# An audio tower of five layers on one core: the next round's head moved to earlier steps, with a third buffer for h and TensorE fillers beside the GELU

## The chip, the core and the metric

One NeuronCore of a Trainium2 chip runs the whole program. The core has a matrix engine (TensorE, PE in the rows; its weight loads are PEld), a vector engine (VectorE, DVE), a scalar engine for activations (ScalarE, ACT), a general engine (GpSimd, POOL) and a sync engine (SyncE, SP) that issues most DMAs. Each engine works through its own list of instructions in order; between engines only semaphores order the work. The metric is the device time of one execution in microseconds (us).

## The reference

The input is 16 sequences of 256 frames with 64 features. Five layers follow, each added to its input after the first:

1. a convolution over 5 frames to 128 features, ReLU and a norm over all tokens (252 tokens per sequence are left);
2. a differential-attention block: layernorm, 16 half heads of width 8 in 8 pairs, `attn[:, :, 0] - lam * attn[:, :, 1]`, an RMS norm per head, an output projection, a layernorm, a residual, then an MLP of 512 with GELU between two layernorms;
3. an attention of 8 heads of width 16 and a mixture of 64 experts with the two best per token;
4. a causal attention of 16 heads of width 32;
5. a second mixture of 16 experts.

The change touches layer 2 and the attention and routing of layer 3 only:

```
h = layernorm(a, n2_w, n2_b) + x_res
z = layernorm(h, mln1_w, mln1_b)
z = gelu(z @ mW1.T + mb1)
z = layernorm(z, mln2_w, mln2_b)
z = z @ mW2.T + mb2
return z + h
```

All of it is in float32.

## The kernel before

The kernel runs in phases: S (weights turned and folded), A (convolution), B (layers 2 and 3 up to the routing), C (the 64 experts), D (layer 4 and the routing of layer 5), E (the 16 experts). Phase B works in 8 rounds of two sequences, that is 504 tokens as 4 tiles of 126. A round has three parts:

- its **head**: the features of the round are turned to rows (`hT` to `psG` to `h`), normed (`u`), normed again (`nh_`), turned back to features (`xTh`) and projected to queries and keys;
- its **attention of layer 2** (32 steps, one per sequence and half head), its **chain** (the difference of the half heads, projection, residual, MLP with GELU) and its **attention of layer 3** (16 steps);
- its **tail**: projection, layernorm, the scores of the 64 experts, the two best, the rank of each token in its expert and the scatter of the rows to DRAM.

The rounds are crossed by hand. A slot `n` has an X part, the 32 attention steps of layer 2 of round `n`, and a Y part, the 16 attention steps of layer 3 of round `n - 1`. The slots -1 to 9 are run one after the other; slots 1 to 7 have both parts full. The text calls a step X0 to X31 or Y0 to Y15. Beside the steps of X stand the tail of round `n - 2`, the chain of round `n - 1` after the up-projection, the head of round `n + 1` and, on VectorE, the difference pieces of round `n`; beside the steps of Y stand the chain of round `n` up to the up-projection and the query and key projections of round `n + 1`. Slot 7 has no head beside it, since there is no round 8, and slot 1 no tail.

Each engine has the same loop over the steps, and a function `beside(m)` at the end of a step issues what the tables of numbers put at step `m`. `DOWN`, `SQUARES`, `HIDDEN`, `CHAIN_FM`, `CHAIN_Q`, `HEAD_T`, `HEAD_FM`, `TAIL_X2`, `TAIL_TOP` and `TAIL_RANK` (lines 648 to 652) are such steps. Nothing else sets the order: what an engine is given late in a step holds back all that stands behind it in its list.

One attention step runs through four engines. At step `m` TensorE computes the scores of step `m + 2` into one of three banks (`psS`, line 2025), turns the probabilities of step `m` (line 2042) and, at even steps, mixes the values of the two steps before (line 2073). VectorE takes the row maximum of the scores of step `m + 2` (`nmax`, line 1464); at every fourth step it divides a group of four heads (lines 1477 and 1481) and frees the bank `psT` by that. ScalarE takes the exponential (`prob`, line 1088) and copies the turned probabilities (`probT`, line 1101). So a maximum that comes late makes the exponential late and then the turn on TensorE.

GELU needs other activation tables than the exponential. At X7 ScalarE first evicts the fourth part of the up-projection (line 1128), loads the tables of GELU, computes GELU of 2016 columns in one instruction (line 1131) and loads the tables of the exponential again (line 1088); no exponential can run meanwhile.

The buffers that bind the order: `psG` is one PSUM bank used in turn by the tail (its turn, its projection, `x2`, the scores, the rank), the head (the turn of `hT`, the turn of `nh_`) and the query projections. `h` has two buffers, `u` two; the chain of round `n - 1` reads its `h` at X16 (`HIDDEN`, line 1655), POOL adds to the `h` of round `n` in slot `n`, and the head of round `n + 1` writes its own.

POOL does the reciprocal square roots (lines 807 and 809, and `norm_again` at 817 to 823), the second scaling (829), the squares of the MLP's norm (857 to 861), two bias adds (868 and 869) and the scatter DMAs (849), in the order of `x_of_slot` at its place in the code.

Of the kernel before, what the change touches and what calls it, by code (L numbers as in the profile page):

```python
# [100 lines left out]
def build_in(nc, T, out, ctx):  # L101
# [154 lines left out]
    xTh = sb("xTh", [P, PAIR])  # L256
    h_odd = sb("h_odd", [TOK, TILES, D])
    rows_of_hx = lambda i: hx_all[:, i * TILES * D:(i + 1) * TILES * D].rearrange("p (t d) -> p t d", t=TILES)
    h_of, u_of, nh_ = (h, h_odd), (u, rows_of_hx(ROUNDS - 2)), rows_of_hx(ROUNDS - 1)
    dn = sb("dn", [TOK, TILES, D + 1])  # L260
    sqm = sb("sqm", [TOK, TILES])
    with ExitStack() as phase_b:
# [385 lines left out]
    TAIL_X2, TAIL_TOP, TAIL_RANK = 8, 15, 18  # L648


    DOWN, SQUARES, HIDDEN, CHAIN_FM, CHAIN_Q = 10, 13, 16, 21, 24
    HEAD_T, HEAD_FM = 16, 22


    DIFFERENCE, PROJECTED, HEAD_V, UP_FM = 4, 6, 9, 12
# [114 lines left out]
    def _(pool):  # L770
# [92 lines left out]
        def x_of_slot(n):  # L863
            t, c, r, hd = n - 2, n - 1, n, n + 1
            if exists(t):
                rstd("B", t, 0, TILES, tl_mv[:, :, 1], tail_eps, tl_e[:, :], tail_rstd, tl_r[:, :], tail_aggr)
            if exists(r):
                g.tensor_tensor(u_of[r % 2][:, :, :], u_of[r % 2][:, :, :], bc(rowb["L0_attn_n2_b"][:, :], 1, [TOK, TILES, D]), ALU.add)
                g.tensor_tensor(h_of[r % 2][:, :, :], h_of[r % 2][:, :, :], bc(b2m[:, :], 1, [TOK, TILES, D]), ALU.add).then_inc(h_biased.sem, 1)
            if exists(c):  # L870
                squares(c)
                rstd("B", c, 0, TILES, mm2[:, :], down_e, ln_e[:, :], down_r, ln_r[:, :], down_var)
                norm("B", c, 2)
            if exists(hd):
                rstd("B", hd, 0, TILES, hd_mv[:, :, 1], hd_eps, hd_e[:, :], hd_rstd, hd_r[:, :], hd_aggr)
            if exists(c):
                norm_again(c, ln_mv, ln_r, (ln_rstd, 3), again_v, again_w, again_e, again_r, again_link, again_rstd)
                scaled_again(c, um_, again_r, n_, again_rstd, (ln_out, 3), again_out)
            if exists(hd):
                norm_again(hd, hd_mv, hd_r, (hd_rstd, 1), hd_again_v, hd_again_w, hd_again_e, hd_again_r, hd_again_link, hd_again_rstd)  # L880
                scaled_again(hd, u_of[hd % 2], hd_again_r, nh_, hd_again_rstd, (hd_out, 1), hd_again_out)
            if exists(r):
                piece_rstd(r, 0)
            if exists(t):
                scatter_rows(t)
            if exists(r):
                piece_rstd(r, 1)

        def y_of_slot(n):
            if exists(n):  # L890
                piece_rstd(n, 2)
                norm("B", n, 0)
                norm("B", n, 1)
                hold(pool, h_biased, "B", n, 1)
                g.tensor_tensor(h_of[n % 2][:, :, :], h_of[n % 2][:, :, :], u_of[n % 2][:, :, :], ALU.add)
# [394 lines left out]
    def _(dve):  # L1290
# [211 lines left out]

        def head_norms(i, m):

            hd, ud = h_of[i % 2], u_of[i % 2]
# [424 lines left out]
    def _(pe):  # L1930
# [204 lines left out]
        def tail_of_round(i, m):  # L2135
# [46 lines left out]
        def chain_after_up(i, m):  # L2182

            if m in (0, 2, 4, 6):
                c = m // 2
                if c == 0:
                    hold(pe, fm_ready, "B", i, 2)
                else:
                    hold(pe, up_act, "B", i, c)
                mmul(psS[3][:, 0:PAIR], w1m[:, c * P:(c + 1) * P], xTc[:, :], start=True, stop=True).then_inc(up_psum.sem, 1)  # L2190
            if m == DOWN or m == SQUARES:
                if m == DOWN:
                    hold(pe, gelu_out, "B", i, 1)
# [48 lines left out]

        def head_heads(i, m):
# [292 lines left out]
```

## Time and profile before

| | |
|---|---|
| median of 3 runs | 2541.19 us (2534.09 to 2545.22) |
| the profiled execution's own time | 2534.15 us |
| its span, first to last instruction | 2532.5 us |
| mean granted TensorE clock | 0.896 of full |
| TensorE busy / VectorE / ScalarE / GpSimd | 84% / 46% / 48% / 35% |
| slot 2 of phase B, first exponential of X to that of slot 3 | 379.2 to 512.3 us |
| slots 1 to 7 of phase B | 250.1 to 1163.4 us |

The profile is one execution. The granted clock is the share of the TensorE clock that the throttle let through; it has two levels here, 1.00 and 0.50, which are 2.4 and 1.2 GHz. A matmul's float32 record appears twice for one instruction of the program, once per pass, save for turns (one record each). In the timeline, a time in brackets is how long the engine had been idle before the row, and who ended that.

### The profile page before, as it was taken

How to read it: one execution, taken by the hardware profiler on the slowest of the kernel's cores; microseconds unless marked ns; L12 is line 12 of the kernel's file. 1: busy time of each engine (PE TensorE's matmuls, PEld its weight loads, DVE VectorE, ACT ScalarE, POOL GpSimd, SP SyncE). 2: the span in 40 equal slices, each digit the busy share in tenths (PEclk: the TensorE clock that was granted, in tenths of full speed). 3: DMA queues.
4: the chain of work that ended last, by engine and by line, in shares of the span. 5: the costliest groups of instructions: out<-in, count | busy, mean ns of one | idle time of the engine just before them, and what ended most of it. 6: DMA issues, size and time to landing. Idle time of an engine off the chain costs nothing.

```text
span 2532.5 us, 39510 instructions
## 1 busy us (share of the span) xinstructions
PE 2125.6 (84%) x13119; PEld 1551.0 (61%) x13119; DVE 1160.0 (46%) x3578; ACT 1218.7 (48%) x3136; POOL 876.9 (35%) x1008
## 2 busy tenths in 40 slices
PE   3877898988898989896679999599999999996772
PEld 2533545554554545454368888278888888895772
DVE  2435465656455656565411111145554455444554
ACT  0144666666656666664423333145554454552441
POOL 0002313223132323233111111455656654553573
PEclk9768898989878899988889999689999899997996
DMA  6387000000000000000045555100000000000775
GB/s 200 111 333 260 1 1 1 9 1 9 1 8 1 7 1 7 1 6 2 4 145 162 162 160 161 45 10 9 15 9 14 18 13 6 10 10 19 211 210 150
DMA packets 110986, 158.25 MB, mean 62 GB/s; under 512 B 24584, under 2 KB 72765, under 8 KB 105367
## 3 DMA queue, kind: packets, MB, share of 16 engines
q1 hardware_dynamic: 94978, 131.89, 16.6%
q0 software_dynamic: 15808, 23.83, 3.0%
q8 instruction: 109, 1.79, 0.3%
q14 instruction: 91, 0.74, 0.1%
HBM read 90.03 MB, written 71.85 MB: 64 GB/s over the span
## 4 chain that ended last, share of the span: by engine, by line
PE 67%; DVE 10%; issue 5%; DMA 5%; SPq 5%; POOL 4%; ACT 3%; DVEq 0%; POOLq 0%; ACTq 0%
PE psT L2042 11%; PE psS L2020 7%; PE psO L2073 7%; PE psO L2056 5%; PE psS L2025 4%; PE psS L2338 4%; PE psT L2349 4%; DMA arena<-in_L_ffn_b 2%; PE psS L2383 1%; PE psG L2222 1%; PE psS L2386 1%; PE psG L2257 1%; DVE nmax L1464 1%; PE psG L2254 1%; PE psG L2413 1%
## 5 line engine op out<-in xcount | busy, mean ns | idle before, releaser
L1101 ACT COPY probT<-psT 126x504 f32<-126x504 f32 (+2 forms) x896 | 361.0, 434 | 428.9 <-PE psT L2042 226.8
L1088 ACT ACTIVATE prob<-psS,nmax 126x252 f32<-126x252 f32 (+1 forms) x1280 | 511.0, 461 | 101.2 <-DVE nmax L1462 68.3
L2042 PE MATMUL psT<-ident,prob 126*126 126x126 f32 x2304 | 400.1, 295 | 97.0 <-ACT prob L1088 54.0
L1464 DVE TENSOR_REDUCE nmax<-psS 126x2 f32<-126x504 f32 x384 | 257.6, 678 | 371.7 <-PE psS L2025 370.3
L2042 PEld LDWEIGHTS psT<-ident,prob 126*126 126x126 f32 x2304 | 259.3, 149 | 190.8 <-ACT prob L1088 101.9
L2025 PEld LDWEIGHTS psS<-ks,qs 24*126 24x126 f32 (+1 forms) x768 | 116.2, 198 | 152.5 <-issue 122.6
L2056 PE MATMUL psO<-arena,probT 126*126 126x33 f32 x1536 | 194.8, 265 | 0.3
L2025 PE MATMUL psS<-ks,qs 24*126 24x252 f32 (+1 forms) x768 | 194.0, 347 | 0.0
L2056 PEld LDWEIGHTS psO<-arena,probT 126*126 126x126 f32 x1536 | 192.5, 193 | 1.2 <-ACT probT L1101 1.1
L1461 DVE TENSOR_REDUCE nmax<-psS 126x1 f32<-126x126 f32 x256 | 73.5, 287 | 250.3 <-PE psS L2028 248.6
L965 POOL TENSOR_SCALAR k_head<-kT,head_rows 128x252 f32<-128x252 f32 x128 | 118.2, 924 | 143.8 <-PE psS L2028 130.9
L965 POOL TENSOR_SCALAR k_head<-y_all,head_rows 128x252 f32<-128x252 f32 x128 | 117.5, 919 | 123.9 <-PE psS L2028 122.1
L2073 PE MATMUL psO<-probT,v 126*17 126x252 f32 x1024 | 157.3, 436 | 0.8 <-ACT probT L1101 0.8
L1721 DVE COPY arena<-psT 126x256 f32<-126x256 f32 x64 | 27.1, 424 | 257.4 <-PE psT L2349 257.4
L908 POOL DMA_DIRECT2D slot_y<-arena x64 | 48.4, 756 | 275.7 <-DVE arena L1721 264.2
L2338 PE MATMUL psS<-arena 128*128 128x252 f32 x512 | 138.2, 414 | 0.0
L2020 PE MATMUL psS<-k_head,qT 128*126 128x126 f32 (+1 forms) x512 | 128.2, 361 | 1.0 <-DVE arena L1779 1.0
L2020 PE MATMUL psS<-k_head,y_all 128*126 128x126 f32 (+1 forms) x512 | 125.9, 356 | 0.0
L2338 PEld LDWEIGHTS psS<-arena 128*128 128x128 f32 x512 | 125.2, 327 | 0.6
L1214 ACT ACTIVATE qT<-psS,b1t 128x252 f32<-128x252 f32 x128 | 53.1, 466 | 128.5 <-PE psS L2338 127.2
L2028 PE MATMUL psS<-causal_h,ident_h 126*126 126x126 bf16 x512 | 114.8, 224 | 0.0
L1462 DVE TENSOR_REDUCE nmax<-psS 126x1 f32<-126x252 f32 x256 | 104.6, 409 | 0.1
(408 smaller groups left out, 3862.6 us busy)
## 6 DMA issues: line engine op xcount, KB each, us to landing
slot<-arena SPq DMA_DIRECT2D x34, 1023.8 KB
arena<-in_L_ffn_w SPq DMA_DIRECT2D x128, 256.0 KB
arena<-both_w SPq DMA_DIRECT2D x78, 256.0 KB
slot_x<-arena SPq DMA_DIRECT2D x8, 1008.0 KB
arena<-slot_x SPq DMA_DIRECT2D x64, 126.0 KB
slot_y<-arena POOLq DMA_DIRECT2D x64, 126.0 KB, 3.7
arena<-slot SPq DMA_DIRECT2D x78, 65.0 KB
both_w<-in_L_ffn_w SPq DMA_DIRECT2D x2, 2048.0 KB
```

Source lines behind the costliest of these rows:

```text
L965: g.tensor_scalar(k_head[m % 4][:, :], k_of[i % 2][:, n // 4, b * SEQ:(b + 1) * SEQ], head_rows[:, n % 4:n % 4 + 1], None, ALU.mult).then_ ...
L1088: last = a.activation(prob[m % 2][:, t, 0:keys], psS[m % S_RING][0:TOK, t * 256:t * 256 + keys], ACT.Exp, bias=nmax[:, m % 4, t:t + 1])
L1101: return nc.scalar.copy(dst, src) if eng is act else nc.vector.tensor_copy(dst, src)
L1462: v.tensor_reduce(nmax[:, m % 4, 1:2], s[0:TOK, 256:256 + SEQ], AX.X, ALU.max, negate=True).then_inc(maxed.sem, 1)
L1464: v.tensor_reduce(nmax[:, m % 4, :], s[0:TOK, :].rearrange("p (t k) -> p t k", t=2)[:, :, 0:SEQ], AX.X, ALU.max, negate=True).then_inc(max ...
L2020: last = mmul(bank[0:TOK, at:at + keys], q[:, g, tile(2 * b + t)], k_head[m % 4][:, 0:keys], start=True, stop=False)
L2025: last = mmul(bank[0:TOK, at:at + keys], q[j:j + 3 * hd, g, tile(2 * b + t)], k[j:j + 3 * hd, g, b * SEQ:(b + 1) * SEQ], start=True, stop= ...
L2028: last = mmul(bank[0:TOK, at + t * TOK:at + (t + 1) * TOK], ident_h[0:TOK, 0:TOK], causal_h[:, :], start=False, stop=True)
L2042: last = nc.tensor.transpose(psT[m % 2][0:TOK, c * SEQ + t * TOK:c * SEQ + (t + 1) * TOK], prob[m % 2][:, t, c * TOK:(c + 1) * TOK], ident ...
L2056: last = mmul(psO[0:TOK, at:at + vd + 1], probT[m % 2][:, c * SEQ + t * TOK:c * SEQ + (t + 1) * TOK], v_of(2 * b + c, n // heads_a_value), ...
L2073: last = mmul(psO[j:j + vd + 1, 0:SEQ], v_of(2 * b + c, n // heads_a_value), probT[k % 2][:, c * SEQ:(c + 1) * SEQ], start=c == 0, stop=c ...
L2338: last = mmul(psS[2 * p + half][:, (c % 2) * 256:(c % 2) * 256 + CAP], we1[s % N].rearrange("p (f c) -> p c f", c=NC_F)[:, c, :], xeT[p][: ...
```

## The change

The head of the next round moves: the turn of `hT` on TensorE from X16 to X6, its eviction and statistics on VectorE from X17 to X7, the activation that makes `hT` on ScalarE from X13 to X3, the norm on VectorE from X19 to X10, the turn back to features from X22 to X16 and its eviction on ScalarE from X23 to X17. `h` gets a third buffer, since the new head is now written before the chain of the round before last has read its own. The waits that guard `psG` and the buffers move with it. On VectorE the first difference piece moves from X19 to X22, and the statistics of the hidden rows from X16 to X17. On POOL the head's root comes before the squares, and the head's second norm before the chain's. At X7 TensorE gets 16 matmuls (`WARM_GELU`) whose result is not used, behind a wait for the last eviction of the up-projection.

The core of the diff:

```
-    h_of, u_of, nh_ = (h, h_odd), (u, rows_of_hx(ROUNDS - 2)), rows_of_hx(ROUNDS - 1)
+    h_third = sb("h_third", [TOK, TILES, D])
+    h_of, u_of, nh_ = (h, h_odd, h_third), (u, rows_of_hx(ROUNDS - 2)), rows_of_hx(ROUNDS - 1)
+    WARM_GELU = 16
-    HEAD_T, HEAD_FM = 16, 22
+    HEAD_T, HEAD_FM = 6, 16
...
# POOL, x_of_slot
-            if exists(c):
-                squares(c)
-                rstd("B", c, 0, TILES, mm2[:, :], down_e, ln_e[:, :], down_r, ln_r[:, :], down_var)
-                norm("B", c, 2)
             if exists(hd):
                 rstd("B", hd, 0, TILES, hd_mv[:, :, 1], hd_eps, hd_e[:, :], hd_rstd, hd_r[:, :], hd_aggr)
             if exists(c):
-                norm_again(c, ...)
-                scaled_again(c, ...)
+                squares(c)
             if exists(hd):
                 norm_again(hd, ...)
                 scaled_again(hd, ...)
+            if exists(c):
+                rstd("B", c, ...)
+                norm("B", c, 2)
+                norm_again(c, ...)
+                scaled_again(c, ...)
...
# VectorE
-            if m == HEAD_T + 3:
+            if m == HEAD_T + 4:
                 norm_apply("B", i, 0, tiles(hd), ud, hd_rstd, hd_out, hd_mv, hd_r)
-            if m == 19:
+            if m == 22:
                 piece_of_difference(i, 0)
+            if m == HIDDEN + 1:
                 norm_stats("B", i, 2, tiles(hm_))
...
# TensorE
+            if m == 7:
+                hold(pe, up_act, "B", i, NC_F)
+                for _ in range(WARM_GELU):
+                    mmul(psS[3][:, 0:P], ident[:, :], w1m[:, 0:P], start=True, stop=True)
-                    elif exists(i + 2):
-                        hold(pe, hd_fm_ready, "B", i + 2, 1)
                     elif exists(i - 1):
                         hold(pe, slots_ready, "B", i - 1, 1)
             if m == HEAD_T:
-                    hold(pe, top_diff, "B", i - 3, 1)
+                    hold(pe, tail_aggr, "B", i - 3, 1)
             if m == HEAD_FM:
                 hold(pe, hd_again_out, "B", i, 1)
+                    hold(pe, top_diff, "B", i - 3, 1)
```

On TensorE, from the last up-projection of a slot (`psS<-xTc,w1m`, X6) to the turn of `x2` (`psG<-ident,x`, X9), the kernel before has these rows; `psS<-ks,qs` are scores, `psT<-ident,prob` the turn and `psO<-probT,v` the mix:

```order
L2190 MATMUL psS<-xTc,w1m 128x504
L2025 MATMUL psS<-ks,qs 126x252 x2
L2042 MATMUL psT<-ident,prob 126x126 x4
L2025 MATMUL psS<-ks,qs 126x252 x2
L2042 MATMUL psT<-ident,prob 126x126 x4
L2073 MATMUL psO<-probT,v 17x252 x4
L2025 MATMUL psS<-ks,qs 126x252 x2
L2042 MATMUL psT<-ident,prob 126x126 x4
L2082 MATMUL psT<-ident,k_head 126x128 x2
L1997 MATMUL psG<-ident,x 128x126 x4
```

and the changed kernel these:

```order
L2195 MATMUL psS<-xTc,w1m 128x504
L2246 MATMUL psG<-ident,hT 126x128 x4
L2028 MATMUL psS<-ks,qs 126x252 x2
L2045 MATMUL psT<-ident,prob 126x126 x4
L2199 MATMUL psS<-w1m,ident 128x128 x16
L2028 MATMUL psS<-ks,qs 126x252 x2
L2045 MATMUL psT<-ident,prob 126x126 x4
L2076 MATMUL psO<-probT,v 17x252 x4
L2028 MATMUL psS<-ks,qs 126x252 x2
L2045 MATMUL psT<-ident,prob 126x126 x4
L2085 MATMUL psT<-ident,k_head 126x128 x2
L2000 MATMUL psG<-ident,x 128x126 x4
```

The head's turn of `hT` stands at X6 now, and the 16 fillers stand between the turn of X7 and the scores that X8 issues.

On VectorE, from the hidden rows (`hm_`, X16) on, the kernel before has:

```order
L1655 SCALAR_TENSOR_TENSOR hm_<-dn,ln_r,h_odd 126x128 x4
L1412 BN_STATS ln_st<-hm_ 126x6 x4
L1416 BN_AGGR ln_mv<-ln_st 126x2 x4
L1464 TENSOR_REDUCE nmax<-psS 126x2
L1477 RECIPROCAL rden<-psT 126x8
L1481 TENSOR_TENSOR o_all<-psT,rden 126x4x2x16
L1508 COPY h_odd<-psG 126x512
L1412 BN_STATS hd_st<-h_odd 126x6 x4
L1416 BN_AGGR hd_mv<-hd_st 126x2 x4
L1464 TENSOR_REDUCE nmax<-psS 126x2
```

and the changed kernel, from the same place:

```order
L1657 SCALAR_TENSOR_TENSOR hm_<-dn,ln_r,h_odd 126x128 x4
L1466 TENSOR_REDUCE nmax<-psS 126x2
L1479 RECIPROCAL rden<-psT 126x8
L1483 TENSOR_TENSOR o_all<-psT,rden 126x4x2x16
L1414 BN_STATS ln_st<-hm_ 126x6 x4
L1418 BN_AGGR ln_mv<-ln_st 126x2 x4
L1466 TENSOR_REDUCE nmax<-psS 126x2
```

The maximum of step 19 and the division of a group of heads (X17) stand ahead of the hidden rows' statistics, and the head's copy and statistics are gone from here.

At X7 of the changed kernel VectorE has the head between the two maxima, ahead of the second half of `x2` (`x<-x,tl_r`, X8):

```order
L1466 TENSOR_REDUCE nmax<-psS 126x2
L1510 COPY h<-psG 126x512
L1414 BN_STATS hd_st<-h 126x6 x4
L1418 BN_AGGR hd_mv<-hd_st 126x2 x4
L1466 TENSOR_REDUCE nmax<-psS 126x2
L1544 SCALAR_TENSOR_TENSOR x<-x,tl_r,r_L_ffn_ln_b 126x128 x4
```

Before, both maxima stood next to each other there; the second one waits for the scores that TensorE now issues behind the fillers.

## Rows read from the trace of the kernel before

**Rows 1.** Page, busy time, share of the span and instructions of each engine:

```profile
PE 2125.6 (84%) x13119; PEld 1551.0 (61%) x13119; DVE 1160.0 (46%) x3578; ACT 1218.7 (48%) x3136; POOL 876.9 (35%) x1008
```

**Rows 2.** Timeline, slot 2 at X7: start, length, engine, line, idle before:

```profile
397.37 1.28 ACT L1131 ACT_TABLE_LOAD   x1
...
398.67 1.88 ACT L1131 ACTIVATE gamma_e<-arena 128x2016 f32<-128x2016 f32 x1
...
400.57 1.28 ACT L1088 ACT_TABLE_LOAD   x1
...
402.75 1.10 PE L2042 MATMUL psT<-ident,prob 126*126 126x126 f32 x4 [4.69 <-ACT prob L1088]
```

**Rows 3.** Windows: stretch, its us, busy us of PE PEld DVE ACT POOL, PEclk:

```profile
400.20:413.80 13.60, 11.05 (x46) 6.97 (x47) 2.94 (x7) 7.63 (x16) 7.26 (x4) 0.50 0.01 2
```

**Rows 4.** Windows, X8 to X12 of slots 2 and 6, sum of slots 1 to 7:

```profile
401.90:415.30 13.40, 12.55 (x56) 8.24 (x56) 2.46 (x5) 6.24 (x16) 5.99 (x4) 0.55 0.01 2
...
938.60:948.60 10.00, 9.11 (x57) 5.89 (x57) 2.65 (x5) 6.21 (x16) 6.02 (x4) 0.78 0.00 0
...
sum 88.60, PE 82.36 PEld 53.33 DVE 16.81 ACT 43.31 POOL 42.21; mean PE 11.77 PEld 7.62 DVE 2.40 ACT 6.19 POOL 6.03
```

**Rows 5.** Timeline, VectorE in slot 2: the head, and the first difference piece:

```profile
432.32 0.68 DVE L1508 COPY h_odd<-psG 126x512 f32<-126x512 f32 x1
...
433.04 0.87 DVE L1412 BATCH_NORM_STATS2 hd_st<-h_odd 126x6 f32<-126x128 f32 x4
...
433.94 0.38 DVE L1416 BATCH_NORM_AGGREGATE hd_mv<-hd_st 126x2 f32<-126x6 f32 x4
...
437.75 1.72 DVE L1423 TENSOR_SCALAR hx_all<-h_odd,hd_mv,hd_r 126x128 f32<-126x128 f32 x4
...
439.51 0.61 DVE L1599 SCALAR_TENSOR_TENSOR oc<-o_all,neg_lam 126x128 f32<-126x128 f32 x2
```

**Rows 6.** Timeline, TensorE at X18 and X22 of slot 2, X18 of slot 7:

```profile
432.56 0.62 PE L2042 MATMUL psT<-ident,prob 126*126 126x126 f32 x4 [2.56 <-DVE o_all L1481]
...
444.05 0.62 PE L2042 MATMUL psT<-ident,prob 126*126 126x126 f32 x4 [3.69 <-DVE o_all L1481]
...
1095.61 0.62 PE L2042 MATMUL psT<-ident,prob 126*126 126x126 f32 x4 [2.88 <-DVE o_all L1481]
```

**Rows 7.** Windows, X16 to X26 of slots 1, 3, 7, sum of slots 1 to 7:

```profile
295.70:321.60 25.90, 22.30 (x128) 13.55 (x127) 16.56 (x52) 15.88 (x37) 12.16 (x18) 0.87 0.00 1
...
558.40:586.30 27.90, 21.56 (x142) 13.11 (x141) 22.12 (x80) 15.95 (x38) 14.46 (x21) 0.94 0.02 5
...
1088.30:1114.70 26.40, 23.42 (x134) 14.43 (x134) 18.38 (x67) 15.16 (x37) 10.74 (x14) 0.81 0.01 4
...
sum 199.40, PE 172.38 PEld 106.11 DVE 145.20 ACT 111.04 POOL 99.24; mean PE 24.63 PEld 15.16 DVE 20.74 ACT 15.86 POOL 14.18
```

**Rows 8.** Timeline, eight matmuls of 129 columns at either clock level:

```profile
420.04 1.94 PE L2199 MATMUL psS<-w2m,gamma_e 128*126 128x129 f32 x16
...
1178.43 3.67 PE L2199 MATMUL psS<-w2m,gamma_e 128*126 128x129 f32 x16 [1.48 <-ACT gamma_e L1131]
```

**Rows 9.** Timeline, slot 2: exponential and turn of X4; hT at X13:

```profile
387.66 0.82 ACT L1088 ACTIVATE prob<-psS,nmax 126x252 f32<-126x252 f32 x2
...
388.54 0.65 PE L2042 MATMUL psT<-ident,prob 126*126 126x126 f32 x4
...
418.78 0.82 ACT L1110 ACTIVATE hT<-y_all,bn_c,bn_s 128x504 f32<-128x504 f32 x1
```

**Rows 10.** Timeline, POOL and VectorE beside each other in slot 2; x2 in slot 8:

```profile
398.48 1.26 POOL L869 TENSOR_TENSOR h<-h,b2m 126x512 f32<-126x512 f32 x1
...
398.70 1.98 DVE L1542 SCALAR_TENSOR_TENSOR x<-x,tl_r,r_L_ffn_ln_b 126x128 f32<-126x128 f32 x4
...
400.63 3.69 POOL L857 TENSOR_TENSOR arena<-gamma_e 128x1008 f32<-128x1008 f32 x2 [0.89 <-ACT gamma_e L1131]
...
1175.10 1.14 DVE L1542 SCALAR_TENSOR_TENSOR x<-x,tl_r,r_L_ffn_ln_b 126x128 f32<-126x128 f32 x4 [0.23 <-POOL tl_r L809]
```

More of the change, by code:

```diff
@@ L868, in x_of_slot @@
                 g.tensor_tensor(u_of[r % 2][:, :, :], u_of[r % 2][:, :, :], bc(rowb["L0_attn_n2_b"][:, :], 1, [TOK, TILES, D]), ALU.add)
-                g.tensor_tensor(h_of[r % 2][:, :, :], h_of[r % 2][:, :, :], bc(b2m[:, :], 1, [TOK, TILES, D]), ALU.add).then_inc(h_biased.sem, 1)
-            if exists(c):
-                squares(c)
-                rstd("B", c, 0, TILES, mm2[:, :], down_e, ln_e[:, :], down_r, ln_r[:, :], down_var)
-                norm("B", c, 2)
+                g.tensor_tensor(h_of[r % 3][:, :, :], h_of[r % 3][:, :, :], bc(b2m[:, :], 1, [TOK, TILES, D]), ALU.add).then_inc(h_biased.sem, 1)
             if exists(hd):
@@ L876, in x_of_slot @@
             if exists(c):
-                norm_again(c, ln_mv, ln_r, (ln_rstd, 3), again_v, again_w, again_e, again_r, again_link, again_rstd)
-                scaled_again(c, um_, again_r, n_, again_rstd, (ln_out, 3), again_out)
+                squares(c)
             if exists(hd):
@@ L881, in x_of_slot @@
                 scaled_again(hd, u_of[hd % 2], hd_again_r, nh_, hd_again_rstd, (hd_out, 1), hd_again_out)
+            if exists(c):
+                rstd("B", c, 0, TILES, mm2[:, :], down_e, ln_e[:, :], down_r, ln_r[:, :], down_var)
+                norm("B", c, 2)
+                norm_again(c, ln_mv, ln_r, (ln_rstd, 3), again_v, again_w, again_e, again_r, again_link, again_rstd)
+                scaled_again(c, um_, again_r, n_, again_rstd, (ln_out, 3), again_out)
             if exists(r):
@@ L894, in y_of_slot @@
                 hold(pool, h_biased, "B", n, 1)
-                g.tensor_tensor(h_of[n % 2][:, :, :], h_of[n % 2][:, :, :], u_of[n % 2][:, :, :], ALU.add)
+                g.tensor_tensor(h_of[n % 3][:, :, :], h_of[n % 3][:, :, :], u_of[n % 2][:, :, :], ALU.add)
         pool.wait_ge(cleared.sem, 16 * CLEARS)
@@ L1503, in head_norms @@
         def head_norms(i, m):
-            hd, ud = h_of[i % 2], u_of[i % 2]
+            hd, ud = h_of[i % 3], u_of[i % 2]
             if m == HEAD_T + 1:
@@ L1654, in chain_after_up @@
                 for t in range(TILES):
-                    last = v.scalar_tensor_tensor(hm_[:, t, :], dn[:, t, 0:D], ln_r[:, t:t + 1], h_of[i % 2][:, t, :], ALU.mult, ALU.add)
+                    last = v.scalar_tensor_tensor(hm_[:, t, :], dn[:, t, 0:D], ln_r[:, t:t + 1], h_of[i % 3][:, t, :], ALU.mult, ALU.add)
                 link(last)
+            if m == HIDDEN + 1:
                 norm_stats("B", i, 2, tiles(hm_))
@@ L2146, in tail_of_round @@
                 hold(pe, x2_ready, "B", i, 1)
+                if exists(i + 3):
+                    hold(pe, h_ready, "B", i + 3, 1)
                 turn_to_features("B", i, x2, tail_fm_psum)
@@ L2156, in tail_of_round @@
                 if exists(i + 3):
-                    hold(pe, h_ready, "B", i + 3, 1)
+                    hold(pe, hd_fm_ready, "B", i + 3, 1)
                 for t in range(TILES):
@@ L2217, in chain_after_up @@
                         hold(pe, qs1_ready, "B", i, group)
-                    elif exists(i + 2):
-                        hold(pe, hd_fm_ready, "B", i + 2, 1)
                     elif exists(i - 1):
                         hold(pe, slots_ready, "B", i - 1, 1)
+                    else:
+                        hold(pe, hd_fm_ready, "B", i + 2, 1)
                     mmul(psG[:, 0:PAIR], wq1[:, group, :], xTc[:, :], start=True, stop=True).then_inc(q1_psum.sem, 1)
@@ L2240, in head_norms @@
                 hold(pe, hd_again_out, "B", i, 1)
+                hold(pe, h_ready, "B", i, 1)
+                if exists(i - 3):
+                    hold(pe, top_diff, "B", i - 3, 1)
                 turn_to_features("B", i, nh_, hd_fm_psum)
```

## The prediction

> **What bounds the kernel now.** I read the page first: TensorE is busy 84% of the span, no other engine half of it [rows 1]. The change touches phase B alone, so I read slots 1 to 7 there, which hold the seven GELUs that stand beside attention, and in them two stretches where TensorE loses time.
>
> The first is the GELU at X7. ScalarE loads tables from 397.37, runs GELU from 398.67 and loads tables again until 401.85; TensorE's next turn has waited 4.69 us when it starts at 402.75 [rows 2]. Then the granted clock stands at 0.50, 1.2 GHz, from 400.2 to 413.8 [rows 3]: TensorE had hardly any work in the gap before the fall, and runs the following steps slowly. From the exponential of X8 to that of X12 slot 2 takes 13.4 us at a mean clock of 0.55; slot 6, at 0.78, takes 10.0; all seven take 88.6 [rows 4].
>
> The second is X16 to X26, 199.4 us in the seven slots [rows 7]. There VectorE is late. At X18 TensorE waits 2.56 us, at X22 3.69 us, each time for a division on VectorE that frees the bank of the turns [rows 6]. Ahead of these divisions stand, in VectorE's list, the statistics of the hidden rows (1.25 us, as the head's in rows 5: 0.87 and 0.38), the head's copy and statistics (0.68 + 0.87 + 0.38 = 1.93 us), its norm (1.72 us) and the first difference piece (from 439.51 to some 441.4, about 1.9 us) [rows 5]. Slot 7 has no head beside it and still waits 2.88 us at X18 [rows 6]: there the statistics of the hidden rows alone are enough. Slot 3, at a clock of 0.94, takes 27.9 us; slot 7, with one wait and a clock of 0.81, takes 26.4 [rows 7].
>
> **The change part by part.** All terms are against the profiled execution's own 2534.15 us (span 2532.5 and 1.65 around it), which is 7.0 under the median of 2541.19.
>
> *Fillers.* Eight matmuls of 129 columns take 1.94 us at full clock and 3.67 at half [rows 8], so sixteen of 128 take about 3.9. The four turns of hT, now at X6, add 0.65 (as the four in rows 9). Together 4.55 us in a gap of 4.69; with two semaphores and the scores that now come behind them, I count the next turn 0.3 us late, 7 x 0.3 = +2.1. In slot 8, without attention, the down-projection waits for GELU and then runs at half clock (the 3.67 of rows 8); fillers push it back by about 1.4 and the clock gives about that back: 0.
>
> *Clock after GELU.* If TensorE works through the gap, X8 to X12 run at 2.4 GHz. The floor is TensorE's own work: 13.4 x 0.55 = 7.4 us in slot 2, 10.0 x 0.78 = 7.8 in slot 6; the ceiling is slot 6's 10.0. I take 9.2, nearer to slot 6, because exponentials, copies and GELU's aftermath on ScalarE don't scale with that clock: 7 x 9.2 = 64.4 against 88.6, -24.2 (-36.8 by the floor, -18.6 by the ceiling).
>
> *hT at X3.* Its activation takes 0.82 us [rows 9]. At X3 ScalarE has it ahead of the exponential of X4, which starts at 387.66, and the turn of X4 follows at 388.54 as soon as that is done [rows 9]. There is no slack, and X4 to X7 are dense, so GELU starts later: 6 slots with a head x 0.8 = +4.8 (between 0 and that). At X13, where it leaves, the next turn waits for TensorE's own down-projection; nothing comes back.
>
> *Head on VectorE at X7 and X10.* The 1.93 us at X7 lie in the GELU gap, where VectorE waits for scores. But the maximum of X8 now waits for scores behind the fillers, and x2's second half stands behind that maximum: I work it out to run from about 403.8 instead of 398.70, and the turn of x2 at X9 wants it at about 406.5. Alone it takes 1.14 us (slot 8), beside POOL's bias add 1.98 [rows 10]: it began at 398.70 and could go on when the add ended at 399.74. POOL's squares (3.69 us from 400.63, 1.85 each) [rows 10] now start after the head's root, near 402, and lie where x2 lies. Bounds: x2 in time (0), or behind one instruction of squares and then the sum of squares, about 2.5 us late in six slots (+15). I take 0.3 in each, +2.0, since VectorE got through at the first end of an instruction in rows 10.
> By the Trainium skill (SBUF — State Buffer, section "SBUF: two separate sides") VectorE with two SBUF inputs and GpSimd share a port pair that whichever starts first holds for its whole instruction. Rows 10 agree with it. The page doesn't say who is next when both queue; if POOL is, the rule gives the +15.
>
> *X16 to X26.* The copy, statistics and norm leave, 1.93 + 1.72 us of VectorE; the difference piece goes to X22, behind the division of X21, with light steps after it; the maximum and the division of X17 come ahead of the hidden rows' statistics, 1.25 us sooner. So the wait at X22 goes (3.69), that at X18 falls to about 1.3 (2.56 - 1.25). Slot 3, if its waits are those of slot 2, would fall from 27.9 to 27.9 - 3.7 - 1.2 = 23.0 [rows 6, 7]. Where the clock still falls after the smaller wait, slot 7 is the pattern: 26.4 - 1.2, and 0.6 for the four turns of the head that slot 7 has not: 25.8. The norm of the hidden rows at X18 has one step less for POOL's root behind it, but three small instructions of the tail stand between. The wait for the tail's slots ahead of the first query projection (X24) ends a step earlier on VectorE: no cost. The difference piece's late root on POOL still precedes the scatter that waits for the slots at X23: 0. Late next is VectorE itself: what stays from X14 to X18 is about 2.4 us a step, near TensorE's pace. I take 24.3, the middle of 23.0 and 25.8, for slots 2 to 6, which had 199.4 - 26.4 - 25.9 (slot 1) = 147.1 [rows 7]: 5 x 24.3 = 121.5, -25.6. Slots 1 and 7 have half the burden: -2.4 each. Together -30.4 (-8 if the clock and the wait at X18 stay as in slot 7, -40 if all run at 2.4 GHz).
>
> Sum: +2.1 - 24.2 + 4.8 + 2.0 - 30.4 = -45.7, so 2488.5 for an execution like the profiled one, and 2495.5 from the median. Falls of the clock are what makes runs differ, and fewer are left; I say 2492.
>
> **The rivals.**
> 1. *The clock falls at X18 all the same.* For it: 2.88 us of waiting were enough in slot 7; against it, 1.3 are left. Then the head gives 8 to 10 us and GELU 15: 2515.
> 2. *All falls go.* GELU by the floor (-36.8 + 2.1 + 4.8 = -29.9) and X16 to X26 by -40: -70, 2464. For it: slot 3 ran at 0.94 with such waits still there [rows 7]; against it, slot 7 fell after a single one.
> 3. *x2 becomes the wait*, behind POOL's squares: 13 us more, about 2507.
> 4. *Slower: the fillers outlast the gap.* If the clock is at half when they run, they take 16 x 3.67 / 8 = 7.3 us and end 3.3 us late in seven slots, +23; with hT's +4.8 and nothing gained, 2534 + 28, or about 2569 from the median. It decides from 0.25 us for one filler ((4.69 - 0.65) / 16) where no clock is won. Against it: the clock is full up to 400.2.
> 5. *The time comes back*: TensorE reaches X26 sooner but waits there for the roots behind POOL's scatter, or the chain of Y takes it: within 0.5%, about 2538.
>
> **How the numbers follow.** My forecast 0.50 (its own range 2472 to 2514), rival 1 0.16, rival 2 0.14, rival 3 0.08, rival 4 0.07, rival 5 0.05. The 80% range is 2456 to 2532: it takes in rivals 1 to 3 and leaves out rivals 4 and 5 and a little below rival 2. Half a percent, about what this measurement can tell from no change, is 12.7 us: faster means under 2528.5. All of the forecast, rivals 2 and 3 and two thirds of rival 1 lie there: 0.82; the same 0.11; slower 0.07.
>
> **What would show it.** In the changed kernel: a clock of 1.00 through X8 to X12 and 9 to 10 us there; the first turn after GELU at once behind the fillers, within half a microsecond of the exponential's end; the turn of X22 without a wait, that of X18 with less than 2 us; X16 to X26 near 24. Fillers of 0.46 us, a turn of x2 waiting for VectorE by microseconds, or a clock of 0.50 from X18 on would make the prediction wrong.

## The result and the profile after

The changed kernel takes 2500.99 us (median of 4 runs, 2494.56 to 2502.54) against 2537.64 us (4 runs, the three of the table and a fourth of 2531.34) of the kernel before on the same chip: 0.984 of its time, with a 95% interval of 0.981 to 0.988. The forecast was 2492, in a range of 2456 to 2532. Direction and size are right, but two terms of the sum are wrong by 31 and 21 us in opposite directions, so the size is partly luck.

The profiled execution took 2502.54 us (span 2500.8, mean granted clock 0.913). Its timeline at X7 of slot 2, with the same columns as [rows 2, 10]:

```profile
385.34 1.28 ACT L1133 ACT_TABLE_LOAD   x1
...
385.87 3.74 PE L2199 MATMUL psS<-w1m,ident 128*128 128x128 f32 x32
...
386.63 1.88 ACT L1133 ACTIVATE gamma_e<-arena 128x2016 f32<-128x2016 f32 x1
...
388.53 1.28 ACT L1090 ACT_TABLE_LOAD   x1
389.50 3.74 POOL L859 TENSOR_TENSOR arena<-gamma_e 128x1008 f32<-128x1008 f32 x2
...
390.67 6.43 DVE L1544 SCALAR_TENSOR_TENSOR x<-x,tl_r,r_L_ffn_ln_b 126x128 f32<-126x128 f32 x4
...
390.71 0.65 PE L2045 MATMUL psT<-ident,prob 126*126 126x126 f32 x4 [0.68 <-ACT prob L1090]
...
393.32 2.31 POOL L861 TENSOR_TENSOR arena<-arena 128x1008 f32<-128x1008 f32 x1
...
395.71 1.25 POOL L863 TENSOR_TENSOR arena<-arena 128x504 f32<-128x504 f32 x1
...
397.16 1.10 PE L2000 MATMUL psG<-ident,x 126*128 126x126 f32 x4 [3.35 <-DVE x L1544]
...
397.85 0.83 ACT L1090 ACTIVATE prob<-psS,nmax 126x252 f32<-126x252 f32 x2 [3.40 <-DVE nmax L1466]
```

The fillers do what they were put there for: 3.74 us at full clock from 385.87 (32 records, two for each of the 16), in the gap where ScalarE loads tables, runs GELU and loads tables. The next turn starts at 390.71 after 0.68 us of idle, where it was 4.69. But VectorE's `x2` now starts at 390.67, after POOL's squares have begun at 389.50, and takes 6.43 us where it took 1.98 [rows 10]; the turn of `x2` on TensorE waits 3.35 us for it, and the maximum queued behind `x2` makes the exponential wait 3.40. VectorE alone, from the maximum of X8 on, operation by operation:

```profile
390.07 0.68 DVE L1466 TENSOR_REDUCE nmax<-psS 126x2 f32<-126x504 f32 x1 [1.91 <-PE psS L2028]
390.67 0.84 DVE L1544 SCALAR_TENSOR_TENSOR x<-x,tl_r,r_L_ffn_ln_b 126x128 f32<-126x128 f32 x1
...
391.44 1.95 DVE L1544 SCALAR_TENSOR_TENSOR x<-x,tl_r,r_L_ffn_ln_b 126x128 f32<-126x128 f32 x1
...
393.31 2.47 DVE L1544 SCALAR_TENSOR_TENSOR x<-x,tl_r,r_L_ffn_ln_b 126x128 f32<-126x128 f32 x1
...
395.70 1.40 DVE L1544 SCALAR_TENSOR_TENSOR x<-x,tl_r,r_L_ffn_ln_b 126x128 f32<-126x128 f32 x1
```

Each of the four operations of `x2` ends about 0.15 us behind the end of one of POOL's four instructions (at 391.4, 393.2, 395.6 and 397.0). At the end of TensorE's wait the clock falls, as it fell behind GELU [rows 3], but later and for a shorter time (window: stretch, its us, busy us by engine, granted clock):

```profile
397.10:403.90 6.80, 6.74 (x28) 4.54 (x29) 3.39 (x9) 1.91 (x4) 2.52 (x5) 0.50 0.00 0
```

X8 to X12 in slots 1, 2 and 6 and the sum of slots 1 to 7, beside [rows 4]:

```profile
271.80:280.30 8.50, 7.45 (x54) 4.82 (x52) 4.95 (x9) 5.61 (x14) 8.11 (x8) 1.00 0.01 2
389.80:405.10 15.30, 11.20 (x58) 7.22 (x57) 10.42 (x14) 6.26 (x16) 9.66 (x9) 0.78 0.00 1
...
900.00:914.50 14.50, 10.40 (x58) 6.42 (x56) 10.43 (x14) 6.24 (x15) 9.63 (x9) 0.76 0.01 1
...
sum 97.10, PE 72.16 PEld 45.79 DVE 65.81 ACT 43.15 POOL 62.41; mean PE 10.31 PEld 6.54 DVE 9.40 ACT 6.16 POOL 8.91
```

Slot 1 has no tail and so no `x2`: 8.5 us at full clock. The others take 14 to 15 us, and the sum is 97.1 where it was 88.6. X16 to X26 in slots 1, 3 and 7 and the sum, beside [rows 7], and TensorE's one wait in slot 3, beside [rows 6]:

```profile
289.60:308.90 19.30, 18.62 (x124) 11.18 (x123) 13.31 (x39) 15.23 (x37) 8.18 (x11) 1.00 0.00 1
...
545.00:566.00 21.00, 19.49 (x138) 12.15 (x138) 18.44 (x67) 15.84 (x39) 8.49 (x12) 1.00 0.01 2
...
1050.00:1072.40 22.40, 20.51 (x134) 12.26 (x133) 18.42 (x67) 15.07 (x38) 8.51 (x12) 0.92 0.00 1
sum 147.80, PE 137.69 PEld 84.43 DVE 123.59 ACT 109.12 POOL 59.02; mean PE 19.67 PEld 12.06 DVE 17.66 ACT 15.59 POOL 8.43
```

```profile
551.16 0.62 PE L2045 MATMUL psT<-ident,prob 126*126 126x126 f32 x4 [1.41 <-DVE o_all L1483]
```

There the sum falls from 199.4 to 147.8. The wait at X22 is gone, that at X18 is 1.41 us, and five slots (1 and 3 to 6) run at 1.00 throughout.

By first exponentials of the steps, all in us and summed over slots 1 to 7:

| stretch | before | after | difference | forecast |
|---|---|---|---|---|
| X0 to X7 (hT) | 106.3 | 108.0 | +1.7 | +4.8 |
| X7 to X8 (fillers) | 56.1 | 56.1 | 0.0 | +2.1 |
| X8 to X12 (clock, x2) | 88.5 | 97.1 | +8.6 | -24.2 + 2.0 |
| X12 to X16 | 69.1 | 69.1 | 0.0 | 0 |
| X16 to X26 | 199.4 | 147.9 | -51.5 | -30.4 |
| X26 to the slot's end, slot 8 up to its first exponential | 443.8 | 440.7 | -3.1 | 0 |
| sum | | | -44.3 | -45.7 |

The two profiled executions differ by 31.6 us only, mostly because phase D, whose code is the same in both, took 9.6 us longer in the second. From its first scores to its last, before and after:

```profile
1655.50:2296.00 640.50, 617.55 (x4607) 543.53 (x4608) 318.10 (x1139) 332.75 (x1093) 369.52 (x401) 0.96 0.04 11
```

```profile
1613.60:2263.70 650.10, 626.84 (x4606) 551.01 (x4607) 318.18 (x1139) 332.57 (x1093) 369.77 (x401) 0.95 0.04 11
```

Over all the profiled executions of this study this stretch takes 640 to 651 us, and it follows no edit. It is scatter between executions and no part of the change; the medians (-36.7) stand between.

### The profile page after: what moved, and what is told of

Same layout as the page of the kernel before. It is cut to its first block, busy times and chain, and to the rows that moved or that the text cites. A ratio compares the mean times of both kernels' runs of the same rounds, so it can differ in the third digit from the quotient of the medians.

```text
span 2500.8 us, 40042 instructions
## 1 busy us (share of the span) xinstructions
PE 2119.6 (85%) x13375; PEld 1561.4 (62%) x13375; DVE 1184.2 (47%) x3578; ACT 1216.9 (49%) x3136; POOL 877.3 (35%) x1008
## 4 chain that ended last, share of the span: by engine, by line
PE 67%; DVE 10%; issue 5%; SPq 5%; DMA 5%; POOL 5%; ACT 3%; DVEq 0%; POOLq 0%; ACTq 0%
PE psT L2045 11%; PE psS L2023 7%; PE psO L2076 6%; PE psO L2059 5%; PE psS L2028 4%; PE psS L2350 4%; PE psT L2361 4%; DMA arena<-in_L_ffn_b 2%; POOL slot L956 2%; PE psS L2395 2%; PE psG L2266 1%; PE psG L2269 1%; DVE x L1544 1%; PE psS L2398 1%; PE psG L2425 1%
## 5 line engine op out<-in xcount | busy, mean ns | idle before, releaser
L2045 PE MATMUL psT<-ident,prob 126*126 126x126 f32 x2304 | 386.8, 288 | 55.1 <-ACT prob L1090 29.9
L2045 PEld LDWEIGHTS psT<-ident,prob 126*126 126x126 f32 x2304 | 250.7, 145 | 146.7 <-ACT prob L1090 69.4
L2028 PEld LDWEIGHTS psS<-ks,qs 24*126 24x126 f32 (+1 forms) x768 | 109.9, 188 | 141.6 <-issue 105.4
L2028 PE MATMUL psS<-ks,qs 24*126 24x252 f32 (+1 forms) x768 | 185.0, 334 | 0.0
L2076 PE MATMUL psO<-probT,v 126*17 126x252 f32 x1024 | 141.2, 400 | 0.8 <-ACT probT L1103 0.8
```

The costliest lines, as they stand in the source:

```text
L2028: last = mmul(bank[0:TOK, at:at + keys], q[j:j + 3 * hd, g, tile(2 * b + t)], k[j:j + 3 * hd, g, b * SEQ:(b + 1) * SEQ], start=True, stop= ...
L2045: last = nc.tensor.transpose(psT[m % 2][0:TOK, c * SEQ + t * TOK:c * SEQ + (t + 1) * TOK], prob[m % 2][:, t, c * TOK:(c + 1) * TOK], ident ...
L2076: last = mmul(psO[j:j + vd + 1, 0:SEQ], v_of(2 * b + c, n // heads_a_value), probT[k % 2][:, c * SEQ:(c + 1) * SEQ], start=c == 0, stop=c ...
```

## The experiments

Theory after the result: (a) the fillers hold the clock through GELU, but they push the maximum of X8, and with it `x2`, under POOL's squares; VectorE then gets one of `x2`'s four operations in per POOL instruction, and the wait causes a new fall of the clock; (b) the gain at X16 to X26 comes from the head that left and the two VectorE pieces that moved. Rival to (a): the head's work at X7 makes `x2` late, or the fillers only shift where the clock falls. Rival to (b): one of the two parts does it alone.

**Without the fillers.** The changed kernel minus

```
-            if m == 7:
-                hold(pe, up_act, "B", i, NC_F)
-                for _ in range(WARM_GELU): mmul(psS[3]...)
```

> The changed kernel without the 16 fillers and the wait ahead of them. Theory: in the changed kernel the four x2 instructions on VectorE (X8) take 6.43 us because the maximum ahead of them waits for scores behind the fillers, so that they fall beside POOL's squares and get in only between two POOL instructions; TensorE then waits 3.35 us at X9 and the clock falls there instead of behind the GELU. Without fillers x2 starts about 1.5 us sooner and mostly ahead of the squares: x2 under 4.5 us, a wait at X9 under 1 us, X8 to X12 at half clock, 12 to 13.4 us a slot (14.3 to 15.3 with fillers), and 5 to 14 us less in all, about 2491. Rival: the fillers earn what they should and x2 is late because of the head's 1.93 us on VectorE at X7; then x2 stays at 6 us, the clock falls behind the GELU and again, X8 to X12 goes to 16 us or more, and the time rises by 8 us or more, to 2509.

Measured: 2510.88 us, 0.986 of before (0.983 to 0.989): not to be told from the changed kernel's 0.984, and not the 2491 expected. X8 to X12 sums to 91.1 us, 6.0 less than with fillers, but X16 to X26 to 163.8, 15.9 more. The timeline at X7 to X9 of slot 2:

```profile
395.16 1.13 DVE L1544 SCALAR_TENSOR_TENSOR x<-x,tl_r,r_L_ffn_ln_b 126x128 f32<-126x128 f32 x4
396.02 3.82 POOL L859 TENSOR_TENSOR arena<-gamma_e 128x1008 f32<-128x1008 f32 x2
...
397.23 1.10 PE L2045 MATMUL psT<-ident,prob 126*126 126x126 f32 x4 [4.25 <-ACT prob L1090]
```

Without fillers the turn waits 4.25 us again. But `x2` takes 1.13 us and three of its four operations are done when POOL's squares begin, though the head is at X7 as in the changed kernel. So it isn't the head that makes `x2` late: the time of the rival (2509) came, its mechanism did not. At X8 to X12 `x2` took back what the fillers gave behind GELU.

**The fillers alone.** The kernel before with the fillers and nothing else.

> The kernel before with the 16 fillers alone. Theory (x2 pushed behind the squares by the fillers): slots 2 to 7 look like slot 7 of the changed kernel, which has no head: X8 to X12 14.3 us against 12.7 before, +1.7 in six slots, and slot 1, which has no x2, falls from 11.8 to 8.6: +7 us, about 2545. X16 to X26 as before. Rival (the fillers keep the clock at 2.4 GHz and x2's lateness needs the head): X8 to X12 falls by 3 us in seven slots, about 2517.

Measured: 2537.24 us, 0.997 (0.995 to 0.999), not the rise to 2545 that was expected. The profiled execution took 2561.65, 24 us more than the median, so its sums (88.6 at X8 to X12, 216.0 at X16 to X26) are read with care. Slot 3, where the head is still at X16:

```profile
539.04 1.92 POOL L858 TENSOR_TENSOR arena<-gamma_e 128x1008 f32<-128x1008 f32 x1
539.16 5.67 DVE L1543 SCALAR_TENSOR_TENSOR x<-x,tl_r,r_L_ffn_ln_b 126x128 f32<-126x128 f32 x3
...
541.04 2.32 POOL L860 TENSOR_TENSOR arena<-arena 128x1008 f32<-128x1008 f32 x1
...
543.44 1.25 POOL L862 TENSOR_TENSOR arena<-arena 128x504 f32<-128x504 f32 x1
...
544.89 0.65 PE L1998 MATMUL psG<-ident,x 126*128 126x126 f32 x4 [2.44 <-DVE x L1543]
```

`x2` has three of its four operations in 5.67 us, one behind each POOL instruction, and its turn waits 2.44 us. So the fillers alone put `x2` under the squares, and X8 to X12 takes the 88.6 us that it took before: gain and loss cancel.

**The squares behind x2.** The changed kernel with one wait more on POOL:

```
             if exists(c):
+                if exists(t):
+                    hold(pool, x2_ready, "B", t, 1)
                 squares(c)
```

> The changed kernel, with one wait more on POOL: its squares wait for x2. Theory: x2 takes 1.2 to 1.5 us, TensorE does not wait at X9, the clock stays at 1.00, and X8 to X12 falls to that of slot 1 in the changed kernel (8.6 us, no x2 there) or up to 9.5: 5 us in six slots, about 2468. Rival 1: the squares end 2.5 us later and the sum of squares at X13 waits for them, so that 2 us a slot come back: about 2482. Rival 2 (the clock falls at X10 whatever x2 does): no change, 2500.

Measured: 2470.76 us, 0.971 (0.968 to 0.974), 30 us under the changed kernel. Slot 2 at X8, then X8 to X12 of slot 2 and the sum:

```profile
393.02 1.13 DVE L1546 SCALAR_TENSOR_TENSOR x<-x,tl_r,r_L_ffn_ln_b 126x128 f32<-126x128 f32 x4
...
394.24 3.69 POOL L859 TENSOR_TENSOR arena<-gamma_e 128x1008 f32<-128x1008 f32 x2 [2.35 <-DVE x L1546]
```

```profile
392.20:400.80 8.60, 7.85 (x58) 5.25 (x56) 6.98 (x12) 6.12 (x15) 6.41 (x4) 1.00 0.00 1
...
sum 60.60, PE 54.76 PEld 36.37 DVE 44.73 ACT 42.73 POOL 47.30; mean PE 7.82 PEld 5.20 DVE 6.39 ACT 6.10 POOL 6.76
```

`x2` takes 1.13 us, the squares begin behind it, the clock stays at 1.00, and all seven slots take 8.6 to 8.7: 60.6 instead of 97.1. X12 to X16 stays at 69.1, so nothing comes back there (rival 1). This confirms (a), within 3 us of the expected time.

**x2 ahead of the maximum.** Cured from the other side, by order on VectorE: the second half of `x2` stands at X7.

```
-            if m == TAIL_X2:
+            if m == TAIL_X2 - 1:
                 hold(dve, tail_rstd, "B", i, 1)
```

> The changed kernel with the second half of x2 on VectorE at X7, ahead of the head's copy and of the maximum that waits behind the fillers; POOL's order is that of the changed kernel. Theory (x2 is late only because it meets the squares, and it meets them because it stands behind that maximum): x2 is done before the squares begin, the turn of x2 at X9 waits for nothing, X8 to X12 about 8.7 us a slot instead of 14 to 15, the fall of the clock at X10 goes, about 2471 us. Rival (x2 now meets the two bias adds of POOL and holds back the head's copy, the head's root and the turn of x2, which wants the copy done): x2 takes about 2 us, the maximum of X8 late by up to 1 us in six slots, 2478; if the squares still meet it, no change from 2501.

Measured: 2464.19 us (2457.32 to 2476.27), 0.964 (0.962 to 0.966). X8 to X12 sums to 60.4, and the timeline of slot 2 has

```profile
387.26 2.29 DVE L1544 SCALAR_TENSOR_TENSOR x<-x,tl_r,r_L_ffn_ln_b 126x128 f32<-126x128 f32 x4
387.55 1.33 POOL L871 TENSOR_TENSOR h_third<-h_third,b2m 126x512 f32<-126x512 f32 x1
...
392.93 3.69 POOL L859 TENSOR_TENSOR arena<-gamma_e 128x1008 f32<-128x1008 f32 x2
```

`x2` meets the second bias add and takes 2.29 us, but inside the gap, long before the squares. Two cures with nothing in common but that `x2` and the squares no longer overlap give the same X8 to X12. That of the two the second has the lower time (0.964 against 0.971) is not explained by X8 to X12 and stays open.

**The squares in halves.** If VectorE is let in once per POOL instruction, shorter instructions must let it through sooner.

```
-            for c in (0, 2):
-                g.tensor_tensor(raw[:, c:c + 2, :], big[:, c:c + 2, :], big[:, c:c + 2, :], ALU.mult)
+            for c in range(NC_F):
+                last = g.tensor_tensor(raw[:, c, :], big[:, c, :], big[:, c, :], ALU.mult)
```

and the first sum likewise in two.

> The changed kernel with POOL's three large instructions of the squares cut into halves (four products of 504 columns instead of two of 1008, two sums of 504 instead of one of 1008); nothing else moves. Theory (POOL holds what both engines need for a whole instruction and VectorE gets in with one of its own after each): the four instructions of x2 need four ends of half the length, about 4.0 us instead of 6.43; the turn of x2 waits about 1 us instead of 3.35, X8 to X12 at least 2.4 us shorter in slots 2 to 7, 2486 us or, where the fall of the clock at X10 goes too, about 2474. Rival (VectorE is held for as long as POOL's squares last, however they are cut): x2 ends where it did, about 6.4 us, 2501.

Measured, slot 2:

```profile
389.39 4.07 POOL L859 TENSOR_TENSOR arena<-gamma_e 128x504 f32<-128x504 f32 x4
...
390.56 4.38 DVE L1547 SCALAR_TENSOR_TENSOR x<-x,tl_r,r_L_ffn_ln_b 126x128 f32<-126x128 f32 x4
...
393.55 1.25 POOL L863 TENSOR_TENSOR arena<-arena 128x504 f32<-128x504 f32 x1
...
395.00 0.65 PE L2003 MATMUL psG<-ident,x 126*128 126x126 f32 x4 [1.30 <-DVE x L1547]
```

`x2` takes 4.38 us instead of 6.43 and its turn waits 1.30 instead of 3.35, as expected: the price goes by POOL's instructions, not by its work. X8 to X12 sums to 80.4, 16.7 less. The time is 2496.79 us, 0.977 (0.972 to 0.983), an interval that still meets the changed kernel's: most of this came back at X16 to X26 (165.5 against 147.8), where the clock fell in slots 2, 3, 5 and 7. The mechanism is confirmed by the durations, the expected 2486 missed.

**Do the fillers pay once x2 is cured?** The kernel with the squares behind `x2`, without the fillers.

> The kernel of the run with the squares behind x2, without the 16 fillers and their wait. Theory (with x2 on time the fillers keep the clock at 1.00 behind GELU): the clock falls behind GELU again, X8 to X12 about 12.6 us a slot instead of 8.65 (sum 88 instead of 60.5), a later fall at X16 to X26 returns in part, about 2503 us. Rival (the fillers only shift where the clock falls, as the run without them seemed to show, where X8 to X12 was 6 us shorter without them): within 8 us of 2471.

Measured: 2512.87 us, 0.985 (0.983 to 0.987), against 0.971 with them. X8 to X12, slot 2 and the sum:

```profile
393.10:406.60 13.50, 12.63 (x56) 8.37 (x56) 4.26 (x9) 6.22 (x15) 10.32 (x9) 0.55 0.01 2
...
sum 93.00, PE 86.93 PEld 57.81 DVE 26.89 ACT 43.34 POOL 66.87; mean PE 12.42 PEld 8.26 DVE 3.84 ACT 6.19 POOL 9.55
```

The fillers are worth 32 us at X8 to X12, and 1.4% of the time, where nothing eats their gain; beside an `x2` under the squares no worth of theirs can be told (0.984 with, 0.986 without). The rival falls.

**The two VectorE pieces back.** The changed kernel with the statistics of the hidden rows at X16 and the first difference piece at X19 again.

```
-            if m == 22:
+            if m == 19:
                 piece_of_difference(i, 0)
-            if m == HIDDEN + 1:
                 norm_stats("B", i, 2, tiles(hm_))
```

> The changed kernel with VectorE's two other pieces where they were: the statistics of the hidden rows at X16, the first difference piece at X19. Theory: the statistics ahead of the division of X17 bring back 1.3 us of waiting at X18 in seven slots, the difference piece at X19 some 1 us at X20 to X22, and the clock falls in some of the slots; X16 to X26 goes from 21.1 to 23.5 us, +17, about 2518. Rival (the head alone loaded VectorE too much, the pieces had slack): within 5 us of the changed kernel's 2501.

Measured: 2527.53 us, 0.992 (0.990 to 0.995). TensorE's wait at X18 of slot 4, its window X16 to X26 and the sum:

```profile
692.41 0.62 PE L2044 MATMUL psT<-ident,prob 126*126 126x126 f32 x4 [2.56 <-DVE o_all L1483]
```

```profile
685.10:711.50 26.40, 23.81 (x138) 15.06 (x138) 18.40 (x67) 15.82 (x38) 10.74 (x14) 0.81 0.02 4
...
sum 177.80, PE 159.81 PEld 98.62 DVE 123.78 ACT 109.32 POOL 72.45; mean PE 22.83 PEld 14.09 DVE 17.68 ACT 15.62 POOL 10.35
```

The wait at X18 is 2.56 us again, and the clock falls at it or just behind it in five of the seven slots; slot 6 waits 2.60 us and stays at 1.00. No wait of over 1 us is left at X22 in any slot, slot 6 at full clock among them, although the difference piece is back at X19. The sum rises by 30 us, not by the 17 expected. The rival (2501) falls; the two pieces were not tried one by one.

**The head back.** The counterpart: the kernel before with the fillers and the two moved pieces, the head at X13 to X23.

> The kernel before with the fillers and the two VectorE pieces moved (first difference piece at X22, statistics of the hidden rows at X17); the head stays at X13 to X23. Against it stand the changed kernel (147.9 us at X16 to X26 in slots 1 to 7), the same with the two pieces back (177.7) and the fillers alone (216.1). If head and pieces add up, X16 to X26 is about 216 - 30 = 186 and the time about 2527 us. If the pieces are what counts, about 155 and 2496. If the head is what counts, about 210 and 2550. The wait at X22 should stay where the head is at X17 to X19, that at X18 should be near 1.3 us.

Measured: 2540.29 us (2523.45 to 2542.33), 0.994 (0.990 to 0.997). TensorE's waits in slot 2, windows of slots 2 and 4, and the sum:

```profile
435.53 1.00 PE L2044 MATMUL psT<-ident,prob 126*126 126x126 f32 x4 [1.40 <-DVE o_all L1482]
...
446.24 1.07 PE L2044 MATMUL psT<-ident,prob 126*126 126x126 f32 x4 [1.28 <-DVE o_all L1482]
```

```profile
429.40:455.30 25.90, 23.12 (x143) 13.74 (x143) 22.00 (x80) 16.04 (x39) 14.00 (x20) 0.87 0.01 3
...
689.70:719.80 30.10, 25.89 (x142) 15.39 (x141) 21.91 (x80) 15.83 (x39) 17.12 (x23) 0.77 0.03 8
...
sum 184.50, PE 163.59 PEld 98.47 DVE 144.18 ACT 110.29 POOL 97.97; mean PE 23.37 PEld 14.07 DVE 20.60 ACT 15.76 POOL 13.99
```

The wait at X18 falls to 1.40 and that at X22 to 1.28 (not kept at 3.69, as I had expected), yet VectorE is busy 22 us of 26 there and the clock still falls. So the wait of 3.69 us at X22 needed both, the head and the difference piece at X19: it is gone without the head (the run before this one) and down to 1.28 with the pieces moved. In these four kernels with fillers X16 to X26 takes 216.0 (neither), 184.5 (pieces), 177.8 (head, with POOL's order and the third buffer) and 147.8 (both). In the traces the two add up, some 30 to 38 us each. The medians say less for each alone: 0.997, 0.994, 0.992 and 0.984; by them the two together gain more than the sum; the first trace, 24 us over its median, may be one reason why the traces say otherwise. How far they add is left open; that neither does it alone is shown.

**hT's activation at X1.** On top of the squares behind `x2`: `if m == HEAD_T - 5` in place of `HEAD_T - 3`.

> The kernel of the run with the squares behind x2, and hT's activation on ScalarE at X1 instead of X3. Theory (hT stands on the path at X3, where it made the step 5.04 us instead of 4.35): X3 back to 4.35 in slots 2 to 6, X0 to X7 of these slots 0.7 us shorter each, about 2467 us against 2470.8. Rival (ScalarE is as much on the path at X1): X1 longer by the same 0.7, no change, 2471.

Measured: 2469.49 us, 0.968 (0.966 to 0.970): no difference that can be told. X0 to X7 of slot 2 in the kernel without this edit, then of slots 2 and 4 with it:

```profile
368.80:384.20 15.40, 13.05 (x75) 7.49 (x74) 5.11 (x11) 11.64 (x28) 0.00 (x0) 1.00 0.00 0
```

```profile
366.60:381.30 14.70, 13.05 (x75) 7.47 (x74) 5.11 (x11) 11.63 (x28) 0.00 (x0) 1.00 0.00 0
607.70:624.00 16.30, 14.71 (x76) 8.24 (x74) 5.10 (x12) 11.65 (x27) 0.00 (x0) 0.90 0.00 0
```

In slots 2 and 3 the 0.7 us come as expected; in slots 4 to 6 the clock is at half for 3.4 us early in the stretch, and it takes 16.3. Without this edit only slot 4 of the three did so (17.0). Together with `x2` ahead of the maximum:

> The changed kernel with x2 ahead of the maximum (at X7) and hT's activation at X1. If the 0.7 us that hT's step gave back in slots 2 and 3 of the run with hT at X1 holds in all slots, about 2461 us against 2464.2; rival: as in slots 4 to 6 of that run a fall of the clock at X1 to X3 takes it back, 2464 to 2470.

Measured: 2476.01 us (2467.35 to 2484.55), 0.969 (0.965 to 0.973). It is above both expected times and not better than either kernel; with it, too, X0 to X7 of slots 4 to 6 takes 16.3.

## Why the prediction was right, step by step

*Fillers: +2.1, measured 0.* They fit in the gap, as worked out from [rows 8]: 3.74 us for the sixteen where I had taken 3.9. X7 is 8.0 us in all kernels, with fillers or without, so what holds it is ScalarE's table loads and GELU.

*Clock after GELU: -24.2.* Right as a mechanism and near in size, but hidden. With `x2` out of the way X8 to X12 is 60.6 us against 88.6, -28.0, between the floor and the ceiling that I had; 8.65 us a slot where I took 9.2. In the changed kernel itself it doesn't show: the clock falls two steps later.

*x2 behind POOL's squares: +2.0 (0 to +15).* This is the step that failed. I wrote that "VectorE got through at the first end of an instruction in rows 10", bounded the lateness by 2.5 us a slot and took 0.3 (1.8 us in six slots, which I wrote as 2.0). But `x2` is four operations. In [rows 10] only one POOL instruction was running and none was ready behind it, so all four ran on at its end; behind the squares' four instructions each operation waits for one of its own. So the turn waited 3.35 us in slots 2 to 6 and 2.44 in slot 7, 19.2 us in all, more than the 15 of my worst case. And the wait has a second price that I had put at nothing: the clock falls at its end. Both together are 97.1 - 60.6 = 36.5 us. So the mechanism of rival 3 happened, at more than twice the 15 us that it rests on, and so did a sign that I had named for a wrong prediction, a turn of `x2` waiting for VectorE by microseconds; X8 to X12 took 14 to 15 us a slot at a clock of 0.76 to 0.78, not 9 to 10 at 1.00. Only the time stayed in the range.
By the Trainium skill (SBUF — State Buffer, section "SBUF: two separate sides") the shared port pair is held for a whole instruction; the halved squares agree, 4.38 against 6.43 us.

*hT at X3: +4.8.* X3 went from 4.35 to 5.04 us in slots 2, 4 and 5, which ran at full clock in both kernels: 0.7 a slot where I took 0.8. The price is as forecast, or nearly; the sum of X0 to X7 rose by only 1.7 since slots 1 and 6 spent less time at half clock and slot 3 more (16.5 to 14.7, 16.3 to 15.4 and 14.7 to 17.0 us). Moving it to X1 does not pay, as the two runs show.

*X16 to X26: -30.4 (-8 to -40).* Mis-sized, outside its own bounds: -51.6 by the windows. The mechanism held: the waits came out as worked out (1.41 at X18 for the "about 1.3" of the text, none at X22). What I mis-sized is the clock. I took the middle between a slot at full clock (23.0) and one with a fall (25.8); four of the five slots 2 to 6 had no fall, and slots 2 and 7 one of 3.4 us each. And 23.0 came from slot 3, whose 27.9 us [rows 7] still had half-speed time in them: TensorE is busy 21.56 us there before and 19.49 after, and those 2.1 us are the difference between 23.0 and 20.9. Some 0.65 of it are the four turns of hT that left [rows 9], the rest is half speed.

The total was right by luck: 31 us too little cost at X8 to X12 (97.1 against 64.4 + 2.0 by the forecast) met 21 us too little gain at X16 to X26, and the rest lies in the small terms. The two may not be independent: in both kernels that cure `x2` alone X16 to X26 takes 155 us, since in slot 6 the clock stands at half for 20.5 us there, which it doesn't in the changed kernel. What sets it off was not tried.

The changed kernel is not the best of these: with `x2` out of the squares' way it takes 0.964 to 0.971 of the time before.

## What to carry to other kernels

When work is put in a gap of one engine, look at every queue that stands behind the gap, and ask what the late pieces now run beside: here a four-operation piece that was free before the gap cost 36.5 us behind it, more than the 28.0 that the filled gap had won. Count a contended piece by its instructions on both engines, not by its duration alone. And measure a cure for idle time (fillers) only with the next wait behind it cured too: the fillers were worth at most 0.3% in two kernels and 1.4% in a third.

## What was not expected of the hardware

- Where `x2` on VectorE (two SBUF operands) and POOL's squares were both ready, they took strict turns: `x2`'s four operations of 0.34 us each took 6.43, 5.67 (three) and 4.38 us beside squares of 1.87, 1.92 and 1.02 us. The maximum beside them, which reads PSUM, took its usual 0.68 us.
- A wait of TensorE inside a busy stretch, 3.35 us in slots 2 to 6 and 2.44 in slot 7 of the changed kernel, went with 6.8 us at 1.2 GHz in every one of them, beginning in the last 2 us of the wait; in the run with halves, waits of 1.30 us were followed by 3.4 or 6.8 us of it in slots 2 to 6. The length of the wait did not settle it: with the squares behind `x2`, the same wait of 1.40 us at X18 left the clock at 1.00 in slots 2 to 5 and was followed by 20.5 us at 1.2 GHz in slot 6.
- Phase D, untouched by any edit, takes 640 to 651 us from one execution to the next, with mean clocks of 0.96 and 0.95.
